# One decoder layer on one core: the Mamba loop's steps in another order on every engine

**Trace summary.** How to read it: one execution, slowest core, us unless ns; L and a number is a source line. 1 busy time by engine, 2 the same in 40 slices (tenths; PEclk the granted TensorE clock), 3 DMA queues, 4 the chain that set the end, 5 groups by cost and what they waited for, 6 DMA issues and landing times. The chain is left out here.

```text
span 1085.4 us, 16766 instructions
## 1 busy us (share of the span) xinstructions
PE 985.3 (91%) x4716; PEld 738.6 (68%) x4716; DVE 894.0 (82%) x1333; ACT 586.2 (54%) x1177; POOL 358.8 (33%) x276
## 2 busy tenths in 40 slices
PE   4999789989998999999999899999999669979996
PEld 3666567767776777777777677677777424368885
DVE  6678599989998998999899899799989658873335
ACT  5554476656675675676567566566656223322221
POOL 0110123434443342443344344343334223422222
PEclk8999899999999999999999999899999869989998
DMA  8114144443543543535335344344433040010001
GB/s 304 38 46 132 51 137 155 143 148 117 162 129 116 159 132 116 174 118 168 122 118 173 116 140 151 116 137 154 141 123 108 13 109 1 0 35 1 1 1 39
DMA packets 95695, 117.89 MB, mean 109 GB/s; under 512 B 7892, under 2 KB 73980, under 8 KB 95118
## 3 DMA queue, kind: packets, MB, share of 16 engines
q1 hardware_dynamic: 95630, 117.20, 34.6%
HBM read 115.74 MB, written 1.44 MB: 108 GB/s over the span
## 5 line engine op out<-in xcount | busy, mean ns | idle before, releaser
L44 PE MATMUL bank<-x_hi,m_w_hi 128*128 128x512 f32 x512 | 214.4, 419 | 6.7 <-DVE m_w_lo L838 3.5
L44 PE MATMUL bank<-x_hi,m_w_lo 128*128 128x512 f32 x512 | 207.1, 405 | 0.0
L44 PE MATMUL bank<-x_lo,m_w_hi 128*128 128x512 f32 x512 | 206.7, 404 | 0.0
L985 POOL TENSOR_SCALAR_AFFINE_SELECT csb<-csb 128x1024 f32<-128x1024 f32 x64 | 78.9, 1233 | 331.0 <-POOLq L982 322.8
L847 DVE TENSOR_TENSOR m_sc<-m_ex,cb 128x384 f32<-128x384 f32 x256 | 174.3, 681 | 1.3 <-ACT m_ex L779 1.3
L582 DVE SCALAR_TENSOR_TENSOR m_v<-bank,conv_w,m_v 128x510 f32<-128x510 f32 (+2 forms) x192 | 141.8, 739 | 10.0 <-ACT m_v L819 2.7
L777 ACT ACTIVATE m_ex<-csb,ncs_tok 128x256 f32<-128x256 f32 x256 | 127.1, 496 | 5.0 <-issue 3.4
L968 POOL TENSOR_TENSOR m_o_lo<-m_raw_o,m_o_hi 128x512 fp32r<-128x512 f32 x64 | 116.7, 1824 | 26.5 <-ACT m_o_hi L811 26.3
L44 PEld LDWEIGHTS bank<-x_hi,m_w_hi 128*128 128x128 f32 x512 | 98.7, 193 | 38.9 <-issue 12.5
L697 PE MATMUL bank<-m_sc,m_x_tok 128*64 128x256 f32 (+1 forms) x1024 | 98.4, 334 | 20.8 <-DVE m_x_tok L855 20.3
L44 PEld LDWEIGHTS bank<-x_hi,m_w_lo 128*128 128x128 f32 x512 | 99.0, 193 | 23.9
(11 more groups left out here) (196 smaller groups left out, 1789.7 us busy)
## 6 DMA issues: line engine op xcount, KB each, us to landing
raw_main<-in_w_main SPq DMA_DIRECT2D x64, 512.0 KB, 3.4
csb<-cs_rows SPq DMA_DIRECT2D x64, 512.0 KB, 4.9
csb<-cs_rows SPq DMA_DIRECT2D x64, 256.0 KB, 5.4
m_raw_o<-in_w_out SPq DMA_DIRECT2D x64, 256.0 KB, 3.7
raw<-in_w_side SPq DMA_DIRECT2D x17, 256.0 KB, 2.7
feat<-in_ctx_tok SPq DMA_DIRECT2D x1, 1536.0 KB, 12.0
xt<-in_xt SPq DMA_DIRECT2D x4, 256.0 KB, 4.2
wk<-in_wk_t SPq DMA_DIRECT2D x1, 1024.0 KB, 6.8
```

Of the source, the lines that this page charges most:

```text
L44: ins = nc.tensor.matmul(out, w, x, start=first and n == 0, stop=last and n == len(pairs) - 1, skip_group_check=extra)
L985: nc.gpsimd.affine_select(out=diag, in_=diag, pattern=[[0, 8], [1, P]], base=0, channel_multiplier=-1, compare_op=ALU.is_ge, fill=masked). ...
```

**Starting point.**

- time, median of 3 runs (lowest to highest): 1088.81 us (1086.27 to 1089.35)
- profiled execution's own time: 1087.23 us
- its span: 1085.4 us
- busy PE, PEld, DVE, ACT, POOL: 985.3, 738.6, 894.0, 586.2, 358.8 us
- window 300 to 900 us: busy PE, DVE, ACT, POOL: 552.57, 540.78, 363.78, 225.30 us
- its granted clock of TensorE: 0.96

**Task.**

```python
proj = hidden_states @ in_proj_w.T
gate, xBC, dt = jnp.split(proj, [INTER, INTER + CONV_DIM], axis=-1)
conv = depthwise_conv(xBC, conv_w) + conv_b          # 4 taps along the sequence
x, Bm, Cm = jnp.split(silu(conv), [INTER, INTER + NG * SS], axis=-1)
y = _ssd(x, Bm, Cm, D, dt, dt_bias)   # scores = (C B^T) * exp(cs_l - cs_s), causal; y = scores @ (x dt) + x D
yg = y * silu(gate)
rstd = rsqrt(mean(yg ** 2 over each of 8 groups) + EPS)
return (yg * rstd * norm_w) @ out_proj_w.T
...
x = _layernorm(x + mamba(x)); x = _layernorm(x + xattn(x, ctx)); x = _layernorm(x + ffn(x))
```

**Modification.** On TensorE, x(p) is projected right after gate(p), then come the scan of p-2, the transposes of p-1 and the whole output projection of p-3 (before: gate, scan, x, half of the output, transposes, other half). The four score products of a tile become one. y_hi, the square and y_lo of a tile go from the step in which y_g is made to the step after. ScalarE's exps and the tanh of x move from the step after into the tile's own. GpSimd waits in each step for that step's y_lo, then does o_lo, the squares' sum and the mask of the next tile. The group's sums go to the scan's bank in place of the transposes'. SyncE loads the decay rows one step earlier in its sequence.

```diff
 # SyncE
             with sp.Fori(1, GROUPS) as g:
                 for j in range(8):
+                    load_rows(*lag(g, j, 1))
                     load_w(g, j)
                     load_o(*lag(g, j, 3))
-                    load_rows(*lag(g, j, 2))
 # TensorE, step
                     project(bank_gate, 0, j % 2).then_inc(S["gate_mm"], 1)
+                if A:
+                    reach(pe, S["x_silu"], p)
+                    project(bank_x, 1, j % 2).then_inc(S["x_mm"], 1)
                 if U:
                     scan(*lag(g, j, 2))
-                if A:
-                    reach(pe, S["x_silu"], p)
-                    project(bank_x, 1, j % 2).then_inc(S["x_mm"], 1)
-                if O:
-                    out_project(og, oj, (0, 1))
                 if T:
...
                 if O:
-                    out_project(og, oj, (2, 3))
+                    out_project(og, oj, range(TT))
...
-                            ins = nc.tensor.matmul(bank_tr[:, 2 * tt:2 * tt + 2], sqa[:, tt * P:tt * P + P],
+                            ins = nc.tensor.matmul(bank_y[:, 2 * tt:2 * tt + 2], sqa[:, tt * P:tt * P + P],
 # ScalarE, step
-                if T:
-                    exps(*lag(g, j, 1), 0)
-                    tanh_x(*lag(g, j, 1))
-                    exps(*lag(g, j, 1), 1)
...
+                if O:
+                    og, oj = lag(g, j, 3)
+                    m = 8 * og + oj
+                    reach(act, S["y_g"], m + 1)
+                    reach(act, S["o_mm"], m - 1)
+                    nc.scalar.activation(y_hi[:, oj % 2, :], yg[:, oj % 2, :], ACT.Copy,
+                                         scale=norm_w[:, bass.ds(m, 1)]).then_inc(S["y_hi"], 1)
+                    reach(act, S["sq_sum"], m if oj == 2 else m - 1)
+                    nc.scalar.activation(sq[:, oj % 2, :], yg[:, oj % 2, :], ACT.Square).then_inc(S["y_sq"], 1)
...
                 if A:
+                    reach(act, S["gate_mm"], p + 1)
...
+                    exps(g, j, 0)
+                    exps(g, j, 1)
                     reach(act, S["x_mm"], p + 1)
...
                         halve(*((g, j + 2) if j < 6 else (g + 1, j - 6)))
+                    exps(g, j, 2)
+                    exps(g, j, 3)
+                    tanh_x(g, j)
 # VectorE
-            def scores(g, j, u):
+            def scores(g, j):
...
+                both = cb[:, bass.ds(g, 1), :, :].broadcast_to([P, 2, BATCH, BLK])
+                nc.vector.tensor_tensor(sc[:, j % 2, :, :].rearrange("p (h b) n -> p h b n", h=2),
+                                        ex[:].rearrange("p (h b) n -> p h b n", h=2), both, ALU.mult)\
                     .then_inc(S["sc"], 1)
 # VectorE, step: new order
#   silu(p-1), token copy (p-2), scores(p-1), w_lo(p+1), gate(p), y_lo(p-3), [sums of a closing group],
#   taps 1 to 3 (p), y_a(p-2), y_g(p-2)
# before:
#   scores 0 (p-1), silu(p-1), scores 1, gate(p), [two sums], y_a(p-2), [two sums], scores 2, y_g(p-2), w_lo(p+1),
#   y_lo(p-2), tap 1 (p), scores 3, taps 2 and 3, token copy (p-1)
 # GpSimd, step
-                if A:
-                    hide_future(g, j)
                 if oj == 7 and not (isinstance(og, int) and og < 0):
                     root(og)
+                if O:
+                    reach(pool, S["y_lo"], p - 2)
                 if U:
...
-                    reach(pool, S["y_sq"], n + 1)
...
+                if O:
+                    add_squares(*lag(g, j, 3))
+                if A and not (isinstance(g, int) and g == GROUPS - 1 and j == 7):
+                    hide_future(*((g, j + 1) if j < 7 else (g + 1, 0)))
```

More of the change, by code:

```diff
@@ L664, in _ @@
             for j in range(2, 8):
+                if j >= 3:
+                    load_rows(0, j - 1)
                 load_w(0, j)
@@ L667, in _ @@
                     load_o(0, j - 3)
-                    load_rows(0, j - 2)
             with sp.Fori(1, GROUPS) as g:
                 for j in range(8):
+                    load_rows(*lag(g, j, 1))
                     load_w(g, j)
                     load_o(*lag(g, j, 3))
-                    load_rows(*lag(g, j, 2))
+            load_rows(GROUPS - 1, 7)
             for j in range(3):
                 load_o(*lag(GROUPS, j, 3))
-                if j < 2:
-                    load_rows(*lag(GROUPS, j, 2))
         @block.tensor
@@ L690, in scan @@
                 reach(pe, S["x_tok"], n + 1)
-                reach(pe, S["sc"], 4 * n + 4)
+                reach(pe, S["sc"], n + 1)
                 reach(pe, S["y_g"], n)
+                if j == 1:
+                    reach(pe, S["ms"], g)
                 for b in range(BATCH):
@@ L728, in step @@
                     project(bank_gate, 0, j % 2).then_inc(S["gate_mm"], 1)
-                if U:
-                    scan(*lag(g, j, 2))
                 if A:
@@ L734, in step @@
                     project(bank_x, 1, j % 2).then_inc(S["x_mm"], 1)
-                if O:
-                    out_project(og, oj, (0, 1))
+                if U:
+                    scan(*lag(g, j, 2))
                 if T:
@@ L739, in step @@
                     reach(pe, S["x_tok"], p - 1)
-                    if O and oj == 0:
-                        reach(pe, S["ms"], og)
                     tj = lag(g, j, 1)[1]
@@ L747, in step @@
                 if O:
-                    out_project(og, oj, (2, 3))
+                    out_project(og, oj, range(TT))
                     if oj == 7:
                         reach(pe, S["sq_sum"], 8 * og + 8)
-                        reach(pe, S["x_tok"], p if T else 8 * GROUPS)
+                        reach(pe, S["y_g"], p - 1 if U else 8 * GROUPS)
                         for tt in range(TT):
-                            ins = nc.tensor.matmul(bank_tr[:, 2 * tt:2 * tt + 2], sqa[:, tt * P:tt * P + P],
+                            ins = nc.tensor.matmul(bank_y[:, 2 * tt:2 * tt + 2], sqa[:, tt * P:tt * P + P],
                                                    t["ones2"][:], start=True, stop=True)
@@ L774, in exps @@
                     reach(act, S["mask"], n + 1)
-                reach(act, S["sc"], 4 * n + u - 3)
+                    reach(act, S["sc"], n)
                 head = 16 * g + 2 * j + h
@@ L811, in step @@
                     nc.scalar.activation(o_hi[:, uj % 2, :], raw_o[:, uj % 2, :], ACT.Copy).then_inc(S["o_hi"], 1)
-                    reach(act, S["y_g"], n + 1)
-                    nc.scalar.activation(y_hi[:, uj % 2, :], yg[:, uj % 2, :], ACT.Copy,
-                                         scale=norm_w[:, bass.ds(n, 1)]).then_inc(S["y_hi"], 1)
                 if A:
+                    reach(act, S["gate_mm"], p + 1)
+                    reach(act, S["gate_s"], p - 1)
+                    nc.scalar.activation(gate_th[:, j % 2, :], bank_gate[:], ACT.Tanh, scale=0.5)\
+                        .then_inc(S["gate_th"], 1)
+                    exps(g, j, 0)
+                    exps(g, j, 1)
                     reach(act, S["x_mm"], p + 1)
@@ L823, in step @@
                         halve(*((g, j + 2) if j < 6 else (g + 1, j - 6)))
-                if U:
-                    reach(act, S["sq_sum"], n if uj == 2 else n - 1)
-                    nc.scalar.activation(sq[:, uj % 2, :], yg[:, uj % 2, :], ACT.Square).then_inc(S["y_sq"], 1)
+                    exps(g, j, 2)
+                    exps(g, j, 3)
+                    tanh_x(g, j)
             steps(act, step)
@@ L839, in halve @@
                                         ALU.subtract).then_inc(S["w_lo"], 1)
-            def scores(g, j, u):
+            def scores(g, j):
                 n = 8 * g + j
[L844 to L848, removed]
+                reach(dve, S["ex"], 4 * n + 4)
+                reach(dve, S["y_mm"], n - 1)
+                both = cb[:, bass.ds(g, 1), :, :].broadcast_to([P, 2, BATCH, BLK])
+                nc.vector.tensor_tensor(sc[:, j % 2, :, :].rearrange("p (h b) n -> p h b n", h=2),
+                                        ex[:].rearrange("p (h b) n -> p h b n", h=2), both, ALU.mult)\
                     .then_inc(S["sc"], 1)
@@ L876, in take_sums @@
                 reach(dve, S["acc_out"], 4 * g + 4)
-                nc.vector.tensor_scalar(ms[:], bank_tr[:, 0:2 * TT:2], 1.0 / (INTER // GROUPS), 4 * GATE_EPS,
+                nc.vector.tensor_scalar(ms[:], bank_y[:, 0:2 * TT:2], 1.0 / (INTER // GROUPS), 4 * GATE_EPS,
                                         ALU.mult, ALU.add).then_inc(S["ms"], 1)
@@ L897, in step @@
                 if T:
-                    scores(*lag(g, j, 1), 0)
                     silu(p - 1, lag(g, j, 1)[1])
-                    scores(*lag(g, j, 1), 1)
+                if U:
+                    ug, uj = lag(g, j, 2)
+                    n = 8 * ug + uj
+                    take_tokens(n, uj)
+                if T:
+                    scores(*lag(g, j, 1))
+                if A and not (isinstance(g, int) and g == GROUPS - 1 and j == 7):
+                    halve(*((g, j + 1) if j < 7 else (g + 1, 0)))
```

(42 more changed lines are left out.)

**Estimate beforehand.** VectorE was taken to set the step of about 11.2 us; relieved of GpSimd's stretching, it would leave TensorE to set about 10.5 us. Saving 63 x 0.7 = 44 us gave about 1044 us, range 1027 to 1070 us.

**Outcome.** The edit saved 4.2% of the run time.

| | before | after |
|---|---|---|
| time, median of 4 runs (lowest to highest) | 1087.54 us (1082.93 to 1089.35) | 1041.38 us (1039.60 to 1042.71) |
| ratio, 95% interval | | 0.9575 (0.9540 to 0.9609) |
| span of the profiled execution | 1085.4 us | 1039.0 us |
| w_lo, first to last start over 64 tiles | 123.8 to 828.7 us | 124.2 to 782.1 us |
| mean step from that | 11.19 us | 10.44 us |

The changed kernel is 46 us faster. The loop begins at the same moment and ends 47 us earlier, so all of the gain lies in the loop.

A forecast was written before the change was run, and what follows sets the result against it.

The forecast's parts named there:

- The stretch: Main loop: GpSimd slows VectorE's SBUF-only scores, y_lo and w_lo; undisturbed, the step is 9.8 us, 1.5 us less.
- TensorE as the next limit: Main loop after the change: VectorE drops below TensorE, which then sets the step at about 10.5 us.
- VectorE's step by a sum of durations: Main loop: VectorE's operations add up to 11.3 us, 9.8 us undisturbed, about 9.4 us plus 0.4 us group sums after.
- the 0.45 us forecast: VectorE's score products: one of 1,536 elements costs 1.74 us instead of 4 x 0.55, saving another 0.45 us.
- The saving of 63 x 0.7 us: Main loop: each of 63 steps gets 0.7 us shorter, 44 us in all.
- x behind gate: TensorE's order: leaves over 7 us of its work between x products, enough for taps, y and silu.
- The way to a slower kernel: VectorE waits for x's start value while GpSimd overlaps scores: up to 0.4 us a step more, 1114 us; chance slower 0.06.

**Why the prediction was right, and where a step of it missed.**

The forecast was 1044 us, the measured time 1041.38 us. The main cause is the one named: GpSimd's operations had been stretching VectorE's, and VectorE had set the step. With GpSimd's new wait for y_lo (the hold) taken out of the changed kernel, 35 of the 46 us are lost. It is not the whole cause: about half of the gain came from the closing of a group, which the prediction did not price.

**The stretch: right.** It was said that w_lo, y_lo and the scores, which read SBUF alone, are slowed while GpSimd works, and that a start behind y_lo puts GpSimd beside operations that read PSUM. In the changed kernel w_lo fell from 1.69 to 1.22 us at the median, y_lo from 1.58 to 0.75 us, GpSimd's o_lo from 1.73 to 1.28 us. With the hold put into the old kernel, and GpSimd's root of a closing group (the power that turns its mean square into a scale) moved ahead of its mask for it, that kernel took 1070.4 us, 17 us less than before, and its plain steps fell to 10.47 us. With the hold alone taken out of the changed kernel it took 1076.6 us, 35 us more, with VectorE full in a plain step of 10.61 us and each closing 3.3 us longer.

The Trainium skill's page "SBUF — State Buffer", section "SBUF: two separate sides", says that VectorE with two SBUF inputs and a GpSimd operation that reads SBUF exclude each other for whole instructions. This case's trace agrees: in the changed kernel without the hold a w_lo that started at 549.60 us, inside an o_lo that ended at 550.84 us, ended at 551.92 us, 1.08 us later, when alone it takes 1.22 us.

**TensorE as the next limit: right.** It was said that TensorE would then set the step at about 10.5 us. It sets it at 10.39 us: over five plain steps it is busy for 52.00 of 52.00 us, while VectorE idles 1.2 us in each. Giving VectorE 0.2 us more a step, by four score products in place of one, left the time at 1042.3 us.

**VectorE's step by a sum of durations: missed in size.** VectorE's step was put at 11.3 us before, 9.8 us undisturbed and 9.4 us in the new order, by adding up what each operation shows. Such a sum counts the tail of each operation that the next one already overlaps: two plain score products start 0.47 us apart and each shows 0.55 us. The old kernel's plain steps took 10.9 us, and one in which no operation of VectorE was stretched (w_lo 1.22, y_lo 0.75, each product 0.55 us) took 8.92 us from w_lo to w_lo, without idle time:

```profile
524.56 1.22 DVE L838 TENSOR_TENSOR m_w_lo<-raw_main,m_w_hi 128x1024 fp32r<-128x1024 f32 x1
...
533.48 1.85 DVE L838 TENSOR_TENSOR m_w_lo<-raw_main,m_w_hi 128x1024 fp32r<-128x1024 f32 x1
```

In the changed kernel's plain steps VectorE is busy 44.61 of 52.00 us, 8.9 us a step. The single score product saved 0.2 us, not the 0.45 us forecast (four times 0.47 us against 1.66 us), and none of it reached the time.

The Trainium skill's page "Perfetto Trace Analysis", section "Per-engine timelines", says that the reported window of such an operation runs up to the acknowledgement of its writes, while the next may begin to fetch its data as soon as the execution is over. The 0.08 us of overlap between two score products agree with it.

**The saving of 63 x 0.7 us: right in total, wrong in its parts.** The mean step of 11.2 us was taken as the plain step; it holds the closings too, so that their gain came into the total without a reason of its own, and that part of the hit is luck. Against TensorE's 10.40 us a step, a group of eight steps cost 91.5 - 83.2 = 8.3 us too much before and 84.6 - 83.2 = 1.4 us after (means of five groups each, by the starts of w_lo). Of the old 8.3 us the six plain steps (65.3 us) made 2.9 us, and the closing step with the one behind it (26.2 us) 5.4 us. Counted so, plain steps gave about 2.9 of the 6.9 us saved a group, and the closing about 4.0 us, for which the prediction had no term. The runs in the old order agree: the hold shortened the 49 plain steps of the loop by 18 us and the seven closings not at all, and with the group's sums in the scan's bank as well the closings fell by 23 us.

At a closing of the old kernel TensorE had waited 1.99 us for the token copy, run the next gate product at a granted clock of 0.59, and left VectorE waiting 3.24 us. With the group's sums in the scan's bank as their only change the old kernel took 1081.2 us, since VectorE then waited 2.7 us for the root. With that bank, the hold and the root ahead of the mask it took 1047.4 us, 40 of the 46 us, and its closing step fell to 13.7 us; with the hold and the root's move but the old bank it had stayed at 16.9 us. The root's move was not run without the hold, so its own share stays open.

**x behind gate: named, but not priced.** Projecting x right after gate was said to leave room enough for taps, y and silu, over 7 us between two x products, and it does; but it is also needed. With the scan put back between gate and x the changed kernel took 1082.2 us: the token copy now comes late on VectorE, so the chain from start value through taps, y, silu, token copy, scan and x closes on itself at 10.80 us a step. The parts don't add up: the hold, the root's move and the bank gave 40 us in the old order, and the rest of the reordering 6 us more, but inside the new order the hold is worth 35 us and the place of x 41 us.

**The way to a slower kernel.** It was that VectorE would wait for each x product's start value before its taps while GpSimd still slowed the scores. The first half came true, a wait of 1.2 us in a plain step. It is slack and not a cost, since TensorE sets the step; the second half did not, as the score product's median, 1.748 us, lies at its minimum.

**What to carry to other kernels.**

When an operation's median lies well above its minimum, look which engine runs beside it before counting the work: here 3.6 us of GpSimd a step stretched nothing once started beside VectorE operations that read PSUM. A mean step over a periodic loop hides the rare step; take the closing or wrap-around step apart for itself, since two waits may stand in it one behind the other, and removing either alone shows little. Judge a new order on one engine together with the orders of the others: a chain that closes over several engines can set the step though none of them is full.

**What the runs showed of the hardware.**

The stretch goes both ways: in the changed kernel without the hold GpSimd's sum of squares, 1.29 us at the median with the hold, took 2.26 us beside a w_lo, and o_lo 2.04 us in place of 1.28 us. The taps, which read one operand from PSUM, were not touched: each of the 192 took 0.73 to 0.75 us in the kernel before, in the changed kernel, where they run beside o_lo and the sum of squares, and in the changed kernel without the hold.

A wait of 1.99 us and about 1 us of two-column matmuls on TensorE were followed by a granted clock of 0.59 over the next 4.2 us, and a wait of 1.58 us there, in the old kernel with the hold, by 0.61 over 4.4 us. In the changed kernel, with the sums in the other bank, that wait is 0.38 us and the granted clock is 1.00 from 486 to 510 us, closing included.
